# Splitting 17 token tiles 8 and 9 instead of 9 and 8 in a vision block with a mixture of neurons

### What does this kernel compute?

```python
h = concat([cls_tok, patches(x) @ W.T + b + pos], axis=1)        # 128 x 17 x 192
h = h + linear_attention(layernorm(h))
xn = layernorm(h)
w_fk = top4(softmax((xn @ W_fk + b_fk) @ emb_fk_n.T))            # weights over 128 neurons
w_rk = top4(softmax((xn @ W_rk + b_rk) @ emb_rk_n.T))
z = einsum('bsr,bsn->bsr', einsum('bsd,ndr->bsnr', xn, f_know), w_fk)
out = h + einsum('bsd,bsn->bsd', einsum('bsr,nrd->bsnd', z, r_know), w_rk)
```

### Which lines change?

One number: the boundary between the segments is tile 8 instead of tile 9. All that is worked out from it follows: segment 0 has 1024 tokens and 16 chunks (8 spare), segment 1 has 1152 tokens and 17 chunks (9 spare); before, segment 0 had 17 and segment 1 had 16. VectorE's copies of spare weights are spread over other tiles: those of the second stage over the first 4 combines instead of 5, those of the third over 9 combines instead of 8, behind a wait for the restore weights that follows combine 8 instead of combine 9 (counted from 0), and those of the fourth over 8 final tiles instead of 9.

```diff
-CUTS = (0, 9, TILES)
+CUTS = (0, 8, TILES)
 NS = len(CUTS) - 1
 TOKS = [(b - a) * TK for a, b in zip(CUTS, CUTS[1:])]
 CHUNK = 4 * 128
```

### What did one profiled run look like?

How to read it: one execution, slowest core, us unless ns; L and a number is a source line. 1 busy time by engine, 2 the same in 40 slices (tenths; PEclk the granted TensorE clock), 3 DMA queues, 4 the chain that set the end, 5 groups by cost and what they waited for, 6 DMA issues and landing times.

```text
span 662.8 us, 16691 instructions
## 1 busy us (share of the span) xinstructions
PE 422.2 (64%) x5533; PEld 307.6 (46%) x5533; DVE 338.5 (51%) x1273; ACT 250.7 (38%) x743; POOL 368.9 (56%) x578
## 2 busy tenths in 40 slices
PE   3899999999987036513999689930077743876000
PEld 3788888888875012102676567620044311333000
DVE  2568888888885037995443264411054231754232
ACT  0425445444442010001677357720067821674000
POOL 2234544544541114777760477776777777772773
PEclk9899999999997555555999779985589965999555
DMA  7113244344369759725895558779978734886332
GB/s 207 45 38 92 82 128 134 94 126 134 98 231 415 273 139 223 202 77 150 251 292 171 166 175 247 226 255 416 381 232 274 253 99 158 270 285 221 105 93 59
DMA packets 58840, 124.55 MB, mean 188 GB/s; under 512 B 12999, under 2 KB 30965, under 8 KB 56533
## 3 DMA queue, kind: packets, MB, share of 16 engines
q1 hardware_dynamic: 46325, 88.43, 42.7%
q0 software_dynamic: 10880, 22.30, 11.2%
q10 hardware_dynamic: 1568, 12.98, 4.8%
HBM read 71.74 MB, written 51.94 MB: 187 GB/s over the span
## 4 chain that ended last, share of the span: by engine, by line
POOL 18%; issue 15%; DMA 13%; PE 13%; ACT 4%; DVE 4%; SPq 1%; ACTq 1%; POOLq 1%; DVEq 0%
POOL xs L1140 9%; POOL G L1145 9%; PE PB L625 8%; DMA m<-W 5%; PE PB L607 4%; DMA G<-ys,IDX 3%; DMA zs<-ROOM 2%; ACT ROOM L746 1%; ACT XBT L738 1%; ACT X L341 1%; DMA ROOM<-xs 1%; ACTq L328 1%; ACT W L341 0%; ACT G L341 0%; DMA G<-zs,IDX 0%
## 5 line engine op out<-in xcount | busy, mean ns | idle before, releaser
L607 PE MATMUL PB<-CST,ROOM 128*96 128x128 f32 (+1 forms) x396 | 76.1, 307 | 83.4 <-issue 45.8
L625 PE MATMUL PB<-W,XBT 96*32 96x128 f32 (+1 forms) x2080 | 99.1, 323 | 35.5 <-ACT XBT L738 22.2
L607 PEld LDWEIGHTS PB<-CST,ROOM 128*96 128x96 f32 (+1 forms) x396 | 42.5, 140 | 118.7 <-issue 97.8
L1145 POOL DMA_INDIRECT G<-ys,IDX x68 | 69.1, 1016 | 47.2 <-DMA ys<-ROOM 26.8
L1140 POOL DMA_INDIRECT xs<-X,IDX x68 | 68.8, 1012 | 33.6 <-issue 32.1
L625 PEld LDWEIGHTS PB<-W,XBT 96*32 96x32 f32 (+1 forms) x2080 | 56.7, 115 | 64.2 <-ACT XBT L738 32.2
L1145 POOL DMA_INDIRECT G<-zs,IDX x68 | 68.2, 1003 | 32.3 <-issue 31.7
L1140 POOL DMA_INDIRECT xs<-HSTG,IDX x68 | 67.8, 997 | 23.2 <-issue 19.8
L746 ACT COPY ROOM<-PB 128x256 f32<-128x256 f32 (+1 forms) x132 | 56.2, 426 | 63.7 <-PE PB L625 58.0
L738 ACT COPY XBT<-PB 96x512 f32<-96x512 f32 (+1 forms) x132 | 63.2, 479 | 36.7 <-PE PB L607 34.5
L1097 POOL TENSOR_TENSOR W<-W 119x1 f32<-119x1 f32 x38 | 8.6, 226 | 96.4 <-DVE W L880 81.8
(11 more groups left out here) (162 smaller groups left out, 830.4 us busy)
## 6 DMA issues: line engine op xcount, KB each, us to landing
ROOM<-xs SPq DMA_DIRECT2D x33, 384.0 KB
zs<-ROOM SPq DMA_DIRECT2D x33, 384.0 KB
W<-rknow SPq DMA_DIRECT2D x4, 3072.0 KB, 25.7
ys<-ROOM SPq DMA_DIRECT2D x33, 256.0 KB
ROOM<-xs SPq DMA_DIRECT2D x33, 256.0 KB
W<-xt SPq DMA_DIRECT2D x19, 357.0 KB, 3.5
xs<-G ACTq DMA_DIRECT2D x1, 6528.0 KB, 21.1
W<-fknow SPq DMA_DIRECT2D x16, 384.0 KB, 4.0
```

The lines of the kernel that those rows point to most:

```text
L607: last = tr(PB[g % 2][0:st.m, t * 128:(t + 1) * 128], XB[:, c % NX, at:at + st.m], ID)
L625: last = mm(PB[2 + n % 4][b * BS:(b + 1) * BS, g * st.n:(g + 1) * st.n], XBT[0:st.m, n % 2, col:col + BS], w[:, at:at + st.n], start=(cc = ...
L1145: pool.indirect_dma_start(out=G[:, t % 3, k, 0:cols], out_offset=None, in_=src, in_offset=bass.IndirectOffsetOnAxis(ap=IDX[:, t, q, k:k + ...
```

### What were the times without the change?

| what | value |
|---|---|
| time, median of 3 | 666.79 us |
| the profiled execution: its time, its span | 664.69 us, 662.8 us |
| PE busy | 422.2 us (64%) |
| GpSimd busy | 368.9 us (56%) |
| VectorE busy | 338.5 us (51%) |
| ScalarE busy | 250.7 us (38%) |
| mean granted TensorE clock | 0.807 |
| indirect DMAs, each of the four groups | 68 issues, about 1.0 us each |

### What was expected?

GpSimd was taken to set the time from the first gather of expert outputs on. Loss at the end, 8.5 us (3.2 and 5.3), minus 5.3 us kept earlier: 3 us more; forecast 669.5 us, range 664.8 to 672.5.

### Did it help?

The edit cost 1.7% of the run time.

The changed kernel takes 678.12 us (median of 4 runs, 676.94 to 679.14) against 666.79 us: a ratio of 1.0169, 95% interval 1.0151 to 1.0188. It is slower, as forecast, but by 11.3 us where 2.7 us were forecast, and outside the range of 664.8 to 672.5 us.

What follows compares the result with a forecast made beforehand.

Steps and rivals of the forecast that it cites:

- An earlier start of GpSimd's middle run: First expert stage: waits for 32 scatters instead of 36 (5.3 us), one chunk less (3.2 us); GpSimd begins about 8.5 us earlier.
- What the middle run keeps of it: End of GpSimd's run of 136 indirect DMAs: near 548 us instead of 553.44 us, not the full 8.5 us earlier.
- one stall of about 3 us, at the tenth tile: GpSimd, ready some 8 us earlier, stalls about 3 us ahead of the tenth tile's combine.
- The reason given for the stall: VectorE's wait for the restore weights stands one tile earlier; their load waits for the second stage's end, 5.3 us earlier.
- one with hardly a gap: GpSimd in the kernel before, 372.64 to 553.44 us: 136 indirect DMAs, 1.33 us each, issued almost without idle time.
- One chunk more in the second and in the last stage: Second and last expert stages: each has a chunk more, worth 3.2 us as measured in the last stage.
- Four final gathers more at the end: Behind the last stage: nine tiles instead of eight are gathered, four times 1.33, or 5.3 us more.

### Why was the prediction right in direction and wrong in size?

**The main cause.** The second expert stage needs its spare weights (those that are copied into buffers ahead of use). The kernel ties the place of these copies in VectorE's program to the segment boundary: they go between the first 4 combines instead of the first 5 (a combine adds up the gathered results of one tile of tokens). The stage also has 18 pairs of copies instead of 16, of which ScalarE takes one in three, so 4.5 pairs go to a combine instead of 3.2. A copy waits until TensorE has used a buffer, and the combine behind it waits too, though its data are there. From the first combine to the one behind the last of these copies, combines started 10.2 us apart in the kernel before and 14.1 us apart in the changed one, while GpSimd needs 10.6 us for a tile (8 indirect DMAs, 1.33 us each). So the combines fell behind, and GpSimd stood idle for 5.34 and 3.65 us. It then reached the ninth tile's gathers late, and stood idle for 6.79 us more until they had landed. With the copies spread over 5 combines and nothing else altered, combines started 11.3 us apart, the first two idle times were gone, and the changed kernel took 667.77 us instead of 678.12 us: 10.3 us less, where the change had cost 11.3. In ratios to the kernel before, which was measured again beside that run, it is 1.0051 instead of 1.0169, or some seven tenths of the loss.

The denser copies cost this much only together with the new split. With the changed kernel's order on VectorE, the kernel before took 668.07 us, 1.0042 of its own time (1.0015 to 1.0069), and its combines started 12.9 us apart. With the order of the kernel before in the middle, the new split took 666.43 us, 1.0018 (0.9993 to 1.0044), an interval that holds 1.

**An earlier start of GpSimd's middle run (the 136 gathers and scatters from the first gather of expert results to the first final gather), forecast at 8.5 us: right.** From the first scatter to the first gather it took 107.8 us instead of 116.0, 8.2 us less, for four scatters and one chunk of 512 rows less ahead of it.

**What the middle run keeps of it, forecast at 5.3 us: wrong, and this step failed.** The run was to end near 548 us, 5.3 us earlier than before, and ended at 556.63 us, 3.2 us later. The prediction counted one stall of about 3 us, at the tenth tile, and put the denser copies at nothing, though the kernel's code has them between fewer combines. With the denser copies undone, the run takes 184.0 us from its first gather instead of 193.3; the forecast, 548 us less a start near 364 us, came to the same 184 us. The sum was that of a kernel whose copies hadn't been packed. That the two agree is luck in part, since the idle times in that run were not where the forecast had its stall: 4.99 us came from the late landing of the ninth tile's gathers, and only 0.69 us stood at the tenth tile.

**The reason given for the stall: wrong in the changed kernel.** The prediction put it down to VectorE's wait for the restore weights, now one tile earlier. With only that wait moved back, the kernel took 677.66 us, and the idle time stayed at 6.34 us. The combine in question waited for a gather, which landed 15.92 us after its last issue. The kernel before already had such a stall, at the same tile, in a run that the prediction called one with hardly a gap:

```profile
464.86 0.97 POOL L1140 DMA_INDIRECT xs<-HSTG,IDX  x1 [2.78 <-DVE HSTG L1056]
```

**One chunk more in the second and in the last stage, forecast at 3.2 us each: too small.** TensorE took 68.1 us for the second stage instead of 62.5, 5.6 us more, so that it ended 3.8 us earlier than before and not 5.3. From the first final gather to the end of GpSimd's wait the four traces with 17 chunks took 62.9 to 64.6 us, against 58.7 us: 4.2 to 5.8 us. The last chunk has only spare weights to use, like the one ahead of it, and in the trace TensorE stands idle twice in the second half of that chunk, 1.01 us for ScalarE's copy of rows and 0.85 us for ScalarE's copy of weights. The second stage ends with the same two, 1.02 and 0.85 us. That this is all of the excess is not shown.

**Four final gathers more at the end, forecast at 5.3 us: right.** 36 gathers and what follows them took 55.8 us instead of 50.6, some 5.2 us more, in all four kernels with this split. The wait ahead of them grew from 11.89 to 22.80 us, since the first segment has four gathers fewer to fill it (5.2 us) and the stage that it waits for takes 5.8 us longer.

So the split alone nearly balances: what the first stage gains, the last stage and the tail take back. Most of the loss came from a second schedule that hung on the same number. With the copies spread over 5 combines the ratio to the kernel before is 1.0051 (1.0022 to 1.0080), close to the forecast, which 669.5 us puts at 1.0040. (The terms as stated sum to 3.2 us; 669.5 us is 2.7 us more.) So the direction holds without the loss that was not counted, but not the mechanism in the middle run, and an extra chunk cost more than was counted.

### What carries over to other kernels?

Where one constant sets a split, look for every schedule that is worked out from it, and price each on the engine that carries it: units of work ahead of each step, times the pace of whoever frees their buffers, against the pace of the engine that waits for the step. An engine that works in order and is half idle (VectorE was busy for 50% of the span) can still hold another one: idle time of its own, 5.13 us in one place, lay in front of copies that waited for TensorE, with the combine of gathers that had landed behind them. Undo such a schedule by itself first; here it was one number, and it gave back 10.3 us.

### What did the hardware show that was not expected?

A gather of 128 rows landed late beside a bulk load. Before the load of the restore weights, the chain of waits shows 3.28 us from issue to landing for one (from 376.62 us) in the kernel before and 4.12 us (from 367.34 us) in the kernel after; during the load, 11.82 us (from 450.80 us) in the kernel before, and 8.77 us (from 439.29 us) and 15.92 us (from 459.95 us) in the kernel after. No run moved or removed the load, so that it is the cause is argued from these times. In the stretch of the load the DMA engines were busy for 0.99 of the time, against 0.64 in the stretch before, in the table of stretches of the kernel after (the columns are the stretch, its length, busy time of PE, PE loads, VectorE, ScalarE and GpSimd, TensorE's clock, DMA share, GB/s):

```profile
363.00:433.00 70.00, 59.33 (x1224) 43.90 (x1224) 31.32 (x124) 45.06 (x116) 47.21 (x47) 0.90 0.64 198
433.00:478.00 45.00, 0.47 (x3) 0.50 (x4) 2.92 (x10) 1.79 (x8) 29.52 (x30) 0.52 0.99 384
```

The Trainium skill, in "DMA: Bandwidth & Descriptors", section "Issuing engines are not separate DMA queues", says that DMAs of all issuing engines run on the same 16 DMA engines and interleave there. The trace agrees in so far as GpSimd's gathers, issued apart from SyncE's load, took 8.77 and 15.92 us to land beside it in the kernel after, and 4.12 us without. Nor did they wait for its end: with the copies spread over 5 combines the ninth tile was combined at 464.66 us, and the first restore weights were copied at 473.87 us.
